# Macaron block on eight cores: seven places for raw weights, mixer weight casts moved, stores of normalised tiles in four parts

**Profile.** How to read it: one execution, slowest core, us unless ns; L and a number is a source line. 1 busy time by engine, 2 the same in 40 slices (tenths; PEclk the granted TensorE clock), 3 DMA queues, 4 the chain that set the end, 5 groups by cost and what they waited for, 6 DMA issues and landing times.

```text
span 4319.7 us, 64689 instructions; the slowest of 8 cores (4311.5 to 4319.7 us)
## 1 busy us (share of the span) xinstructions
PE 4261.4 (99%) x19644; PEld 1916.3 (44%) x19644; DVE 3206.8 (74%) x4799; ACT 1909.0 (44%) x3128; POOL 337.3 (8%) x714
## 2 busy tenths in 40 slices
PE   7999999999999999999999999999999999999999
PEld 3444444444444444444444444444444444444444
DVE  6878878787788875888877777876766667676755
ACT  6633444444444435666665656442332424242311
POOL 0010101010100101110101001000000000000000
PEclk9999999999999999999999999999999999999999
DMA  9997979797977865233321213657585756667474
GB/s 286 301 296 210 285 217 285 221 299 222 279 240 240 264 225 189 92 108 106 97 87 60 88 59 119 209 193 234 182 263 175 255 185 233 214 203 238 166 231 150
DMA packets 224737, 864.12 MB, mean 200 GB/s; under 512 B 27232, under 2 KB 55952, under 8 KB 219024
## 3 DMA queue, kind: packets, MB, share of 16 engines
q1 hardware_dynamic: 179280, 702.63, 50.2%
q0 software_dynamic: 45120, 157.37, 13.0%
HBM read 721.47 MB, written 159.38 MB: 204 GB/s over the span
## 4 chain that ended last, share of the span: by engine, by line
PE 89%; DMA 3%; DVE 3%; issue 2%; SPq 1%; ACT 1%; DVEq 0%; ACTq 0%; POOL 0%; POOLq 0%
PE ps L505 62%; PE ps L552 25%; DMA xe_t<-x 1%; DVE h_t L1149 1%; SPq L1791 1%; PE ps L522 1%; PE ps L540 1%; DMA bt_t<-wr 1%; DMA w_t<-ws_s 1%; PE ps L491 0%; DMA xn_s<-bt_t 0%; PE ps L570 0%; DMA x_t<-x 0%; DVE x_t L1211 0%; DVE ln_t L985 0%
## 5 line engine op out<-in xcount | busy, mean ns | idle before, releaser
L505 PE MATMUL ps<-bt_t,w_t 128*128 128x512 bf16 x6720 | 1464.5, 379 | 8.9 <-ACT cp_t L727 3.8
L505 PE MATMUL ps<-h_t,w_t 128*128 128x512 bf16 x6720 | 1460.2, 379 | 10.7 <-DVE x_t L1211 10.5
L505 PEld LDWEIGHTS ps<-h_t,w_t 128*128 128x128 bf16 x6720 | 656.8, 98 | 806.0 <-issue 15.4
L505 PEld LDWEIGHTS ps<-bt_t,w_t 128*128 128x128 bf16 x6720 | 652.7, 98 | 812.6 <-issue 35.7
L727 ACT ACTIVATE cp_t<-ps 128x512 f32<-128x512 f32 x720 | 429.0, 597 | 1115.7 <-PE ps L505 1015.9
L1149 DVE SCALAR_TENSOR_TENSOR h_t<-ps,b_t,cp_t 128x512 bf16<-128x512 f32 x720 | 536.3, 750 | 409.3 <-PE ps L505 360.0
L1211 DVE TENSOR_TENSOR x_t<-x_t,ps 128x512 f32<-128x512 f32 x600 | 410.4, 684 | 257.8 <-PE ps L505 256.9
L552 PE MATMUL ps<-h_t,w_t 128*128 128x512 bf16 x2048 | 445.0, 379 | 0.9 <-ACT h_t L775 0.5
L552 PE MATMUL ps<-bt_t 128*128 128x512 bf16 x1920 | 416.8, 379 | 0.0
L1175 DVE TENSOR_TENSOR h_t<-h_t 128x1024 bf16<-128x1024 bf16 x512 | 329.7, 685 | 25.9 <-ACT h_t L721 10.8
L552 PEld LDWEIGHTS ps<-h_t,w_t 128*128 128x128 bf16 x2048 | 200.3, 98 | 243.0 <-issue 2.5
(11 more groups left out here) (145 smaller groups left out, 3375.8 us busy)
## 6 DMA issues: line engine op xcount, KB each, us to landing
w_t<-ws_s SPq DMA_DIRECT2D x480, 896.0 KB, 6.2
xs_t<-x_s POOLq DMA_DIRECT2D x144, 256.0 KB, 5.9
ws_s<-w_t SPq DMA_DIRECT2D x224, 128.0 KB, 7.5
xe_t<-x_s POOLq DMA_DIRECT2D x112, 256.0 KB, 6.5
x_s<-x_t SPq DMA_DIRECT2D x56, 512.0 KB, 14.5
xout<-x_t SPq DMA_DIRECT2D x56, 512.0 KB, 7.4
x_t<-x_s SPq DMA_DIRECT2D x56, 512.0 KB, 7.9
x_t<-x SPq DMA_DIRECT2D x48, 512.0 KB, 16.9
```

What stands on the lines that cost most here:

```text
L505: ins = e.matmul(ps[bank[key]][:], wsl[r % NW][:, col:col + P], rhs, start=(k == 0 and prod in (P1, P2, P7)), stop=(k == nk - 1), skip_gro ...
```

**Old kernel.**

| what | before |
|---|---|
| median of 3 runs | 4312.88 us (4311.8 to 4314.58) |
| the profiled execution, its own time | 4321.27 us |
| span of its slowest core | 4319.7 us (cores 4311.5 to 4319.7) |
| PE busy | 4261.4 us, 99% |
| DVE / ACT / POOL busy | 3206.8 / 1909.0 / 337.3 us |
| mean granted clock of each core | 0.998 to 0.999 |
| read and written in DRAM | 721.47 MB, 159.38 MB |

**Reference program.**

```python
def ffn(x, w1, b1, w2, b2):                      # 1024 -> 4096 -> 1024
    return relu(x @ w1 + b1) @ w2 + b2

def hawk(x):                                     # the mixer, along time
    gate, xa = split(x @ w_in.T)
    xc = causal_conv4(xa) + b_conv
    forget, inp = split(xc @ w_gates.T + b_gates)
    alpha = exp(-8 * softplus(forget_base) * sigmoid(forget))
    u = sqrt(1 - alpha**2 + 1e-6) * sigmoid(inp) * xc
    h = scan(h = alpha * h + u)
    return (gelu(gate) * h) @ w_out.T

x = x + 0.5 * ffn(layernorm(x))
x = x + hawk(layernorm(x))
x = x + 0.5 * ffn(layernorm(x))                  # x: 32 x 2048 x 1024, float32
```

**Change tried.** There are three parts. First, raw units have seven places in the order of their first use and not five: units 5 and 6 get places in `xe_t` and in the upper part of `bt_t`, and are loaded at the start. These places are also used by the early norm of tile 2, so its casts wait for unit 5 and the loads of its granules 4 to 7 for unit 6. Units from 7 on use the three places that serve in turn. The last VectorE steps of pair 0 are taken two at a time instead of three, and one norm step is moved by a unit. Second, the pieces of the mixer weights are no longer issued between granule loads. In pairs 1 to 6, GpSimd's queue waits in up 1 for the end of each of its four groups and issues a piece there (as long as there are pieces), and the loads of the norms behind come after the fourth. Third, `keep` stores a normalised tile in four quarters, each as soon as it is scaled.

```diff
@@ -31,7 +31,7 @@
 GRAN = 4 * P
 NPREP = 32
 NRAW = 3
-AHEAD = 5
+AHEAD = 7
 NXA = 4
 NXO = 5
 
@@ -284,7 +284,8 @@
     raw = [bt_t[:, 4096 + i * 2048:4096 + (i + 1) * 2048].rearrange("p (a b) -> p a b", b=GRAN)
            for i in range(2)] + [ln_t[:, 0:4, :]]
 
-    raw_h = [h_t[:, o:o + 2048].rearrange("p (a b) -> p a b", b=GRAN) for o in (12288, 10240, 8192)]
+    raw_h = [place_t[:, o:o + 2048].rearrange("p (a b) -> p a b", b=GRAN)
+             for place_t, o in ((h_t, 12288), (h_t, 10240), (h_t, 8192), (xe_t, 0), (bt_t, 10240))]
     s1_t = [xs_t[:, 2 * i, :] for i in range(2)]
     s2_t = [xs_t[:, 2 * i + 1, :] for i in range(2)]
 
@@ -614,7 +615,10 @@
             xx = granule(n, c)
             if n in early:
                 dst = early[n][:, c, :]
-                if n == 3 and c == 0:
+                if n == 2 and c == 0:
+                    w.wait_ge("acast", 5)
+                    w.wait_ge("sums", 5, 4)
+                elif n == 3 and c == 0:
                     w.wait_ge("lnd", 2, "x", KC - 1)
                     w.wait_ge("lna", 2, "sq", KC - 1)
             else:
@@ -703,7 +707,7 @@
             w.wait_ge("unit", *key)
             w.wait_ge("b1h")
             if (hf, m) == (0, 4):
-                w.wait_ge("sums", AHEAD - 1, 4)
+                w.wait_ge("sums", 4, 4)
             c = 2 * m + row
             e.activation(hh8[:, m % 8, HID[row, side], :], ps[bank[key]][:], AF.Relu, scale=0.5,
                          bias=b1h_t[:, c:c + 1]).then_inc(S.sig("act", "hid", *key[1:]), 1)
@@ -853,7 +857,7 @@
                         cast_square(3, 4 + (i - 7) // 4)
                     if i == 2:
                         stat_a(2)
-                    elif i == 6:
+                    elif i == 10:
                         stat_b(2)
                 elif i == 1:
                     blocks(2)
@@ -928,7 +932,7 @@
         t = n % 16
         if n < 4:
 
-            return [] if n < 2 else [("acast", NPREP - 2), ("sums", NPREP - 2, 4)]
+            return [] if n < 2 else [("acast", NPREP - 1), ("sums", NPREP - 1, 4)]
         if n in (4, 5):
             return [("unit", "fu", 1, 15, 1, 1)]
         if n // 16 == 0:
@@ -1396,7 +1400,7 @@
 
         def norm_steps(u):
 
-            if u == 21:
+            if u == 20:
                 yield from variance(2)
             if 9 <= u < 16:
                 yield next(norm2)
@@ -1429,7 +1433,7 @@
                 pass
 
         for hf in (0, 1):
-            for i in range(19 if hf else AHEAD, 16 * hf + 11):
+            for i in range(19 if hf else 5, 16 * hf + 11):
                 prepare(i)
                 if i % 16 in (6, 8, 10):
                     hidden_sums(0, 0, hf, (8 * hf + i % 16 - 6, 8 * hf + i % 16 - 5))
@@ -1443,8 +1447,8 @@
                     elif hf == 1 and m == 2:
                         work = itertools.chain(preparing((NPREP - 1,)), second_pair())
                 add_seven(hf, m, prod)
-                for _ in range(3 if hf == 1 and m >= 2 else 2):
-                    next(work, None)
+                next(work, None)
+                next(work, None)
         for _ in work:
             pass
 
@@ -1522,8 +1526,11 @@
                 pn, pc = prior
                 w.wait_ge("lna", pn, "sq", pc)
                 w.wait_ge("lnd", pn, "x", max(pc, 1))
+            elif n == 2 and c < 4:
+                w.wait_ge("stat", 1, "q")
             elif n == 2:
-                w.wait_ge("stat", 1, "q")
+                w.wait_ge("acast", 6)
+                w.wait_ge("sums", 6, 4)
             elif n == 4 and c < 4:
                 w.wait_ge("acast", NPREP - 1)
                 w.wait_ge("sums", NPREP - 1, 4)
@@ -1601,11 +1608,12 @@
             first_load(0, 1, c)
         def keep(n):
 
+            src, col = xn_of(n)
             for i in range(4):
                 w.wait_ge("xn", n, i)
-            src, col = xn_of(n)
-            e.dma_start(out=xn_s[n - 16].rearrange("p (a b) -> p a b", b=TS),
-                        in_=src[:, :, col:col + TS]).then_inc(S.sig(f"xns{n % 2}", n, by=16), 16)
+                e.dma_start(out=xn_s[n - 16][:, 2 * i * TS:2 * (i + 1) * TS].rearrange("p (a b) -> p a b", b=TS),
+                            in_=src[:, 2 * i:2 * i + 2, col:col + TS]).then_inc(
+                    S.sig(f"xns{n % 2}", n, i, by=16), 16)
             S.also("xns", n)
 
         def load_xn(t):
@@ -1671,8 +1679,6 @@
                 for i, n in enumerate(ns):
                     for c in range(firsts if i == 0 else 0, KC):
                         load_granule(n, c)
-                        if i and c % 4 == 3:
-                            next(hawk_weights, None)
                     if left and i == 0:
                         keep(left[0])
                         keep(left[1])
@@ -1681,10 +1687,13 @@
                     keep(ns[1])
                     load_xn(0)
                     load_xn(1)
+                if behind:
+                    for m in (9, 11, 13, 15):
+                        w.wait_ge("unit", "ffn", f, p, "u", 1, m, P3)
+                        next(hawk_weights, None)
                 for n in behind:
                     for c in range(KC):
                         load_granule(n, c)
-                    next(hawk_weights, None)
 
 
     def sync(e):
```

**After the run.** New time over old: 0.9969, so close to no change.

| what | before | changed |
|---|---|---|
| median of all timed executions | 4315.97 us (11 runs) | 4301.93 us (11 runs) |
| ratio of undisturbed runs | | 0.9969, 95% interval 0.9958 to 0.998 |
| the profiled execution, its own time | 4321.27 us | 4303.31 us |
| its slowest core | core 3, 4319.7 us | core 0, 4301.8 us |
| spans of the eight cores | 4311.5 to 4319.7 us | 4290.4 to 4301.8 us |

In some executions the cores of one die (0 to 3, or 4 to 7), or of both, show a lower granted clock for a while and take longer; they stand in the medians, and ratios and stage losses go by the others, called undisturbed here.

The account below looks back on a forecast made before the run. The prediction took TensorE to bound the kernel almost everywhere, so only its gaps could be won: 4312.9 - 4 (pair 0) - 9 (later pairs) + 4 (late granules) = about 4304 us, range 4293 to 4316.

Parts of the forecast that it names:

- the pieces of the mixer weights, queued ahead of granules: Four fullest later pairs: moving the pieces ends VectorE's 6.1 us wait and TensorE's 2.3 us; at most 2.2 us each, 9 us.
- the fourth piece would cost 4 us: Where up 1 ends: granules behind it land at about 1025 us, needed at 1021.3; 7 us at worst over five pairs, counted 4.
- the places would win 4 of the 8.7 us lost at 75 to 100 us: Pair 0: two more places bring raw units 5 to 9 in earlier; DMA engines are full, so 4 of 8.7 us won.
- Holding tile 2's granules back: Pair 0: half of tile 2's granules move out of the raw units' way; counted within the 4 us won there.
- the quartered stores give 0: Stores of normalised tiles: the quarters wait for nothing that TensorE needs soon, so 0 us.

**Why the prediction was right, and where its terms were off.**

The prediction said 4304 us, from 4312.9, with 4293 to 4316 as its range. The changed kernel took 4301.93 us, and the ratio of undisturbed runs was 0.9969 (0.9958 to 0.998), 13.4 us less. The main cause is two separate ends of waiting, of about the same size: TensorE no longer waits for late work of VectorE and ScalarE in pair 0, whose end comes 9.7 us earlier, and down 0 of pairs 2 to 5 loses 12.2 us less, as small loads no longer queue behind bulk transfers (both as means of eight cores in the profiles, which lie further apart than the timed runs).

**That the pieces of the mixer weights, queued ahead of granules, hold up VectorE and through it TensorE, for 9 us over four pairs: right.** Down 0 of pairs 2 to 5 lost 3.6, 2.8, 3.4 and 2.0 us and now loses none. With the pieces moved alone the kernel took 4307.5 us (ratio 0.9984, some 7 us). With the same pieces left in their stage, only behind the granules and not among them, it had the same ratio, 0.9984. So it is the order in one queue and not the amount of bytes.

**That the fourth piece would cost 4 us, as the granules behind it come 4 us late: the lateness right, its price wrong.** In pair 4 of one core VectorE waited 3.5 us at the first sums, close to the 4 us forecast. It came about otherwise: the piece did not take 20.2 us (a median that also counts five later reads of the same matrices; the 20 pieces alone had 22.0 us) but 8.0 to 11.5 us, and the first granule behind it took some 14 us, which the forecast left out. The step that failed is the price: the forecast gave TensorE a fixed share of VectorE's wait, 2.3 of 6.1, so 1.5 us a pair, and TensorE lost at most 0.2 us in down 1, on any core and in any pair. A wait of 6.1 us had cost it 2.3 us in the kernel before, so an estimate is that the first 3.8 us of such a wait are free; the 3.5 us lie under that.

**That the places would win 4 of the 8.7 us lost at 75 to 100 us, by bringing raw units in earlier: put down to the wrong part for the most.** Pair 0 gave 9.7 us. The waits for raw units did shrink (VectorE's from 9.6 to 7.4 us as a mean of the cores; the 10.6 us that the forecast went by are of the core that waited longest), but TensorE's hole at 75 to 100 us stayed: down 0 of pair 0 loses 9.8 us, before 10.6. The stages where the places can be at work, up 0 and down 0, gave 2.4 us together, 1.7 of them in the second half of up 0. That part loses nothing on any core of the three kernels that have the places; down 0 ranges from 9.8 to 12.9 us in them and from 9.4 to 10.6 us in the five that lack them, so its 0.8 us may be chance. Two profiles on one chip, with and without the places, put the start of pair 1 only 0.3 us apart. The other 7.3 us come from the two small moves in the order of work, which the prediction passed over. In up 1, ScalarE had stood 9.15 us waiting for tile 2's variance, in front of its evictions; now VectorE forms the variance a unit earlier and ScalarE asks four evictions later (3.8 us; in two other profiles without these moves there were 2.6 and 2.7 us to win). In down 1, VectorE did three steps of other work between two additions and TensorE waited for it six times; now it does two (3.5 us). The kernel before with these two moves alone shows both gains in full, -0.1 and 1.6 us lost in the two stages, on the six cores that ran undisturbed. Holding tile 2's granules back, which the prediction counted as a help, gained nothing: alone it made pair 1 begin 2.4 us later, on six cores of one profile.

**That the quartered stores give 0: not settled.** With whole stores the changed kernel took 4301.3 and 4302.4 us, but on a chip where the kernel before takes some 11 us longer than in the runs that the changed kernel was compared with. In the profiles the stage in which the stores could show, down 0 of pair 7, differs by 1.2 us.

So that the total came so close is partly luck. The gain forecast for pair 0 had a cause that gave at most 2.4 us, and the one that gave 7.3 us stood in no term; the 4 us set against the late granules were not lost either. The timed gain was 4.4 us more than the 9 us that were forecast.

The gains also do not add up one by one. Pieces moved alone gave a ratio of 0.9984. Places, small moves and quarters without the moved pieces gave 1.0002, though pair 1 began 9.8 us earlier on the mean core. Both together gave 0.9969. With the pieces still among the granules, down 0 of the later pairs lost from 1.8 to 12.5 us, depending on the core, and the slowest core sets the time. What decides which core is hit, and how often it is the 5.5 us wait for a weight slot that one of them shows, stays open. So it stays open why the small moves alone left the slowest core of a die 9.5 us earlier (three dies, on another chip), and together with places and quarters did nothing for it. So does how the 2.4 us of up 0 and down 0 divide between the two places and the order of the granules; these were not tried apart.

**What to carry to other kernels.**

Before pricing the large part of a change, list each engine that works in program order and look at its longest wait for another engine in the stretch: here one 9 us wait of ScalarE, and three steps of side work instead of two between VectorE's additions, cost TensorE 7.3 us, and two missing buffers at most 2.4. A bulk transfer that nobody needs soon should be issued behind the small urgent loads of the same queue, not among them; which of the two later places it took then made no difference to the time (0.9984 both). Do not scale a short wait's price down from a long one: there may be slack that covers it whole. Compare kernels by the start times of complete records at stage boundaries, on every core, since busy times lose records and the slowest core may be another one, and compare times only with those of the kernel before on the same chip.

**What the runs showed of the hardware.**

A DRAM-to-DRAM cast of 1 MB of float32 took 13.2 to 31.7 us to land (median 22.0, 20 casts, core 3) where most were issued among the other loads of down 0, and 8.0 to 12.2 us (median 9.3) at the group ends of up 1, though the DMA engines' mean share over 900 to 1100 us of that core rose from 0.85 to 0.87. A landing time was here a property of the moment and not of the transfer.

A late load cost TensorE less than it cost VectorE. A wait of VectorE of 6.1 us came with 2.3 us of TensorE waiting for VectorE; in the changed kernel VectorE of core 3 waited 14.0 us in the first pass for such granules, six times and at most 3.4 us at once, and down 1 of pairs 2 to 6 lost at most 0.2 us.

Shorter waits for raw units (VectorE 9.6 to 7.4 us, ScalarE 9.1 to 6.2 us, means of eight cores) in the stretch where the DMA share is 1.04 to 1.05 went with a loss of TensorE in down 0 of pair 0 of 10.6 and then 9.8 us.
